# Attention: the addition for the keys' first half placed behind the next pair of maxima on VectorE, and its high half behind the exponential on ScalarE

### Which function is being tuned?

```python
x = x + 0.5 * ffn(layernorm(x))
x = x + attention(layernorm(x))
x = x + 0.5 * ffn(layernorm(x))          # same mixture-of-experts FFN, 64 experts

def attention(x, qkv_w, qkv_b, out_w, out_b):     # x (4, 1024, 128), 16 heads of 64
    q, k, v = split(x @ qkv_w + qkv_b)
    q, k = rope(q, k)                    # t * cos + swapped(t) * sin
    attn = softmax(einsum('bhqd,bhkd->bhqk', q, k) / sqrt(64))
    return concat(einsum('bhqk,bhkd->bhqd', attn, v)) @ out_w + out_b
```

### What does the change do?

For the keys' first half, `add_terms` moves from the end of one step to the beginning of the next, behind that step's `pair_max`. ScalarE's `high_part` for the same item, in that same step, moves from before the exponential to behind it. No instruction is added or taken away, and no wait is changed. The keys' second half and the queries stay where they were.

```diff
-SIN_AFTER, COS_AFTER, ADD_AFTER, HIGH_AFTER, LOW_AFTER = (3, 3, 2), (3, 2, 2), (3, 3, 4), (3, 4, 4), (4, 5, 4)
+SIN_AFTER, COS_AFTER, ADD_AFTER, HIGH_AFTER, LOW_AFTER = (3, 3, 2), (3, 2, 2), (3, 4, 4), (3, 4, 4), (4, 5, 4)
...
# ScalarE
                 high = item_due(g, HIGH_AFTER)
+                if main_at(g) is not None:
+                    exps(g)
                 if high is not None and high[1] == 1:
                     high_part(*high)
-                if main_at(g) is not None:
-                    exps(g)
...
# VectorE; pair_max of a step g >= 0 stands directly before
                 added = item_due(g, ADD_AFTER)
-                if added is not None and added[1] == 2:
+                if added is not None and added[1] > 0:
                     add_terms(*added)
...
-                if added is not None and added[1] < 2:
+                if added is not None and added[1] == 0:
                     add_terms(*added)
```

### What does the profiler show before the change?

One profiled execution on the slowest core, in us unless ns is written; L12 is line 12 of the kernel. 1 busy time (PEld: TensorE's weight loads), 2 busy tenths in 40 slices (PEclk: granted clock), 3 DMA queues, 4 the chain that ended last, 5 costly groups with the idle time before them and its releaser, 6 DMA issues. The chain is left out here.

```text
span 487.4 us, 7273 instructions; the slowest of 8 cores (482.7 to 487.4 us)
## 1 busy us (share of the span) xinstructions
PE 455.2 (93%) x2266; PEld 309.7 (64%) x2266; DVE 356.0 (73%) x601; ACT 287.2 (59%) x472; POOL 294.6 (60%) x205
## 2 busy tenths in 40 slices
PE   3999999999999889788999999999999989899996
PEld 3886788888887566544444545454456567678874
DVE  5579887777777587886879796879753376587663
ACT  3696566666665565464646556556544328867763
POOL 1438876666665431237988989897985120386663
PEclk9599999999999999999999999999999979999999
DMA  7206666777447001111132212212100036596510
GB/s 196 55 5 171 177 164 176 168 180 160 133 125 221 11 24 27 50 35 41 34 55 57 55 45 53 47 44 50 39 2 23 22 78 182 106 287 151 134 43 22
DMA packets 30213, 44.42 MB, mean 91 GB/s; under 512 B 8736, under 2 KB 20128, under 8 KB 30048
## 3 DMA queue, kind: packets, MB, share of 16 engines
q1 hardware_dynamic: 30176, 43.97, 36.2%
HBM read 37.73 MB, written 0.68 MB: 79 GB/s over the span
## 5 line engine op out<-in xcount | busy, mean ns | idle before, releaser
L312 POOL TENSOR_TENSOR ffn_h_lo<-ffn_h,ffn_h_hi 128x512 fp32r<-128x512 f32 x60 | 78.0, 1301 | 50.5 <-ACT ffn_h_hi L377 50.4
L1004 ACT ACTIVATE arena<-attn_st 128x1024 f32<-128x1024 f32 x64 | 63.6, 1025 | 34.2 <-PE attn_st L1367 23.8
L1137 DVE TENSOR_REDUCE attn_mx<-attn_max 128x2 f32<-128x1024 f32 x60 | 73.1, 1218 | 11.2 <-PE attn_max L1316 10.8
L538 PE MATMUL ffn_bank<-ffn_x_hi,ffn_w_hi 128*128 128x512 f32 x192 | 76.6, 399 | 0.9 <-ACT arena L393 0.5
L539 PE MATMUL ffn_bank<-ffn_x_hi,w_lo 128*128 128x512 f32 x192 | 76.1, 396 | 0.0
L540 PE MATMUL ffn_bank<-ffn_x_lo,ffn_w_hi 128*128 128x512 f32 x192 | 75.1, 391 | 0.0
L459 DVE TENSOR_TENSOR ffn_sgc<-ffn_bank,ffn_cw_wide 128x512 f32<-128x512 f32 x72 | 49.7, 690 | 34.5 <-ACT ffn_bank L403 33.9
L920 POOL TENSOR_TENSOR arena<-arena 128x1024 f32<-128x1024 f32 x29 | 71.0, 2447 | 5.8 <-ACT arena L1004 2.6
L377 ACT ACTIVATE ffn_h_hi<-ffn_h 128x512 fp32r<-128x512 f32 x96 | 60.1, 626 | 16.0 <-DVE ffn_h L462 14.5
L403 ACT ACTIVATE ffn_bank<-ffn_bank 128x512 f32<-128x512 f32 x72 | 41.9, 582 | 45.3 <-PE ffn_bank L540 45.0
L1379 PE MATMUL attn_o_ps<-arena,attn_vp 128*64 128x512 f32 x256 | 63.4, 606 | 0.0
(11 more groups left out here) (218 smaller groups left out, 851.3 us busy)
## 6 DMA issues: line engine op xcount, KB each, us to landing
ffn_cw_wide<-routing SPq DMA_DIRECT2D x72, 256.0 KB, 4.5
ffn_raw<-in_w_pairs SPq DMA_DIRECT2D x64, 192.0 KB, 5.8
arena<-arena SPq DMA_DIRECT2D x84, 64.0 KB, 2.0
attn_rden<-softmax_sums SPq DMA_DIRECT2D x14, 128.0 KB, 3.2
arena<-in_rope SPq DMA_DIRECT2D x1, 1024.0 KB, 8.8
attn_w_raw<-in_w_kq SPq DMA_DIRECT2D x7, 128.0 KB, 3.5
x_sb<-in_x SPq DMA_DIRECT2D x2, 256.0 KB, 3.9
arena<-in_w_v SPq DMA_DIRECT2D x1, 512.0 KB, 9.2
```

The lines of the kernel that those rows point to most:

```text
L312: nc.gpsimd.tensor_tensor(h_lo[:, i % H_RING, :], src, h_hi[:, i % H_RING, :].bitcast(F32), ALU.subtract).then_inc(lo_done, 1)
L538: nc.tensor.matmul(out, hi, mov_hi, start=first, stop=False, **kw)
L1004: nc.scalar.activation(p[:, g % RING, :, :], st[g % 2][:], ACT.Exp, scale=HD ** -0.5).then_inc(exp_done, 1)
L1137: nc.vector.tensor_reduce(mx[:, qt, :, kh], max_out(U, n)[:], AX.X, ALU.max).then_inc(max_read, 1)
```

### What were the times without the change?

| | |
|---|---|
| median of 3 runs | 488.96 us (488.8 to 489.06) |
| profiled execution: its own time; span of the slowest core | 490.31 us; 487.4 us |
| TensorE, VectorE, ScalarE, GpSimd busy | 93%, 73%, 59%, 60% of the span |
| `pair_max` reduction, 60 in the page's group | 1.218 us mean |
| `exps`, 64 | 1.025 us mean |
| `sin_term` idle before, on GpSimd, 21 | 28.1 us, released by the swap's DMA |
| last sums on GpSimd (L920), 29 | 2.447 us mean |

### What did the forecast say?

The prediction took a loop through GpSimd, which the change doesn't touch, to set the attention stage's period. Gain 0.0 per unit and maxima perhaps 0.3 us sooner once summed to -0.2 us: 488.8 us, between 487.8 and 489.8.

### Did it help?

Slower: a run takes 1.2% more time than it did.

The kernel became slower: 494.45 us (493.82 to 496.05 in 4 runs) against 488.96 us, a ratio of 1.0115 with a 95% interval of 1.0099 to 1.0132. The forecast was 488.8 us, between 487.8 and 489.8, with 0.13 for slower.

The account below looks back on a forecast made before the run.

Parts of the forecast that it names:

- The loop through GpSimd: Attention stage: exponential, keys' first half, DMA swap, GpSimd's sine term and sums, next exponential; sets the 23.39 us period, untouched.
- 0.85 us to spare: TensorE's 0.85 us wait for the exponential before projecting the keys' first half, taken to absorb its gains and losses.
- One wait is turned into another, gain 0.0: Before the next scores: reduction ends earlier, high half later (272.05 instead of 271.44); scores start at 272.1 against 272.07 us.
- a unit with an early sine term: Case where GpSimd's sine term is early: TensorE loses some 0.4 us, which vanishes in its wait for the exponential.
- VectorE's operations shift against GpSimd's: Strongest way to be wrong: with the sine term varying 1.28 to 1.70 us, about six units gain 0.3 us each, 487.1 us.

### Why was the prediction wrong?

The main cause: in the changed order each unit's first scores tile waits for the high half of the keys' first half, and the high half now stands at the end of a chain that begins on TensorE itself: the tile before (0.50 us), its reduction (1.22), the addition (0.69), the high half (0.60). TensorE has 1.9 us of other scores to compute meanwhile, and so it idles at least 0.69 us in every unit. The wait has two costs: the idle time itself, and VectorE's later work, which slips by it into GpSimd's instructions. With this one wait taken away from the changed kernel (the tile computed from the queries and keys of the unit before) its time fell from 1.0115 to 1.0015 of the kernel before; with the same wait taken away from the kernel before, nothing was gained (1.0024).

Point by point:

**The loop through GpSimd sets the period and TensorE has 0.85 us to spare: wrong, and this is the step that failed.** The prediction took the 0.85 us that a weight load (PEld) waited for the exponential as TensorE's slack, and let every loss of TensorE vanish in it. But a weight load runs beside the matmuls, as the rows of the kernel before show:

```profile
260.52 1.08 PE L1389 MATMUL attn_st<-arena,attn_ones 128*64 128x512 f32 x4
261.56 0.19 PEld L1259 LDWEIGHTS attn_st<-attn_x_hi,attn_w_hi 128*128 128x128 f32 x1 [0.85 <-ACT arena L1004]
261.56 0.50 PE L1259 MATMUL attn_st<-attn_x_hi,attn_w_hi 128*128 128x512 f32 x1
```

The matmul of the same line has no idle time in front of it, since TensorE was busy with the matmuls of L1389 until 261.60 us. In the 23.4 us unit of the kernel before the only gap of TensorE that its rows showed was 0.77 us before the first scores tile. All other work of the unit was back to back, so the waits that the change added were added to the time: with the same 455.2 us busy on TensorE, the span grew by 4.6 us. The loop through GpSimd is no fiction (exponentials still wait over 1 us for its sums), but it was at best as long as TensorE's own chain, not longer. That it was about as long is suggested by the run of the changed kernel without the first tile's wait: TensorE's 2.96 us before first tiles were gone too, and the attention stage was still 159.6 us long, against 159.4 us in the kernel before. What held it there was not isolated.

**One wait is turned into another, gain 0.0: right for the unit that was looked at, and wrong as a mean.** There TensorE had waited 0.77 us for the reduction and then waited 0.69 us for the high half, as forecast. But in 16 of 48 units the kernel before had no wait at all at this tile, because the sine term came early, and the reduction and the high half both followed the addition side by side. In the new order they are in series, and none of the 48 waits was under 0.69 us. The sum over a core rose from 2.96 to 4.35 us. The prediction had priced a unit with an early sine term at a loss of 0.4 us and let it vanish in the slack.

**VectorE's operations shift against GpSimd's: named, with the sign wrong.** The prediction held a gain of 0.3 us a unit for the strongest way to be off, and in its sum it put this shift at nothing. In fact the old order had tied VectorE to GpSimd: addition, reduction, tile, reduction, low half and cosine term all followed from the sine term, and the cosine term of the keys' second half started 4.59 to 5.18 us after the start of GpSimd's fold (its sum that takes in VectorE's partial sums, with two more additions behind it) in all 48 cases of six units on eight cores, just ahead of GpSimd's second addition, and took 0.77 to 1.02 us. Once the start of that row of work was set by TensorE, it came 4.02 to 6.28 us after the fold. All 22 that came after more than 5.1 us met the second addition and lasted 2.20 to 2.94 us. The reduction behind it was late, and TensorE waited for it, 3.00 us a core. With the cosine table replaced by a PSUM tile, the same 48 terms took 0.70 us each wherever they started, and the change then cost 0.64% instead of 1.15% (the kernel before gained 0.12% by that replacement, within its noise). The Trainium skill, "SBUF — State Buffer", section "Who interferes with whom", says that a VectorE instruction with two inputs in SBUF contends with a GpSimd instruction that reads SBUF, and that whichever starts first keeps the port until it ends. The trace agrees: a term that came 0.2 us after the second addition had begun lasted 2.91 us instead of 0.70 us and ended 0.6 us after that addition.

**ScalarE's part was not priced by itself.** Put alone into the kernel before, the exponential ahead of the high half cost 0.91% too: in the unit looked at, the high half started 1.4 us after the addition was done and TensorE waited 0.67 us, and 14 of 48 cosine terms collided. The two halves of the change don't add up (1.17% and 0.91% alone, 1.15% together). In the changed kernel's unit the high half follows its addition at once (0.03 us behind its end), so the exponential ahead of it had cost nothing more there.

**The expectation that the collisions were the whole story fell as well.** Without them 0.64% was left. The stage of that run is 3.8 us longer than that of the kernel before with the same operand, and 2.1 us of this are waits before first tiles. But 2.9 us of the 3.8 us fall in the last full unit, where on seven of eight cores a sine term started 2.7 to 3.4 us after the last issue of its swap, instead of 1.5 us on all eight cores of the other. So how much of the 0.64% is the wait alone and how much these late sine terms stays open. In the changed kernel itself such late terms stood on three cores; of the 4.9 us by which its stage grew, 0.5 us are not accounted for.

### What carries over to other kernels?

Slack is read from the idle time in front of the matmuls themselves, not from a weight load that waits beside them: where the rows are back to back, TensorE has none. Before two operations on a helper engine are swapped, draw the chain that leads back to the bottleneck engine, since two results that followed one event side by side may then stand in series behind the bottleneck's own last output, in every round. And an order that waits for another engine may be what keeps the two off each other's instructions, so look at where its two-operand work will start once that wait is gone.

### What did the runs show of the hardware that was not expected?

A VectorE multiplication of two SBUF tiles, 128x512, takes 0.70 us by itself, 1.33 us where part of one GpSimd instruction is ahead of it, and up to 2.94 us where it comes just after a 128x1024 GpSimd addition (2.37 us) has begun. A difference of 0.5 us in its start changed its length by 2.1 us. Multiplications of the same size with one operand in PSUM took 0.70 us in all 48 cases and showed none of this.

In the run of the changed kernel with a PSUM tile in place of the cosine table, a sine term waited long for a swap whose transfers had nearly all ended. The DMA view of core 0 from 328.6 to 330.6 us:

```profile
DMA packets 3, 0.00 MB, mean 2 GB/s; under 512 B 1, under 2 KB 1, under 8 KB 3
```

and GpSimd's row:

```profile
330.59 1.29 POOL L904 TENSOR_TENSOR arena<-arena 128x512 f32<-128x512 f32 x1 [3.82 <-DMA arena<-arena]
```

The swap's last issue had ended at 327.32 us and its packets ran until 328.5; three more came between 329.25 and 330.0 us, one after another. A packet of 0.02 MB on the instruction queue had started at 328.25 to 328.5 us. On core 1 of the same run the instruction packet came 0.8 us after the swap's last one, and the sine term started 1.5 us after the last issue, instead of 3.3 us. The eight traces of this case show the same: of 553 sine terms that waited for their swap, 473 started 1.44 to 1.63 us after its last issue had ended and 80 started 2.41 to 3.39 us after it. In each of the 80, a packet on the instruction queue had started 0.1 to 1.3 us after that end; in none of the 473 did one start between 1.2 us before it and 1.0 us after it. The Trainium skill, "Runtime: NRT & Kernel Launch", section "Instruction fetch mechanics", says that each engine's instruction memory is refilled in blocks of 16 KiB over DMA. That such a block holds back the few packets that share its DMA engine is inferred from these times, and no run moved the block to test it.
